# Reordering the first layer, the change of layers and the tail of a two-layer conditioned transformer

### Which function is being tuned?

```python
# layer 0
h = modulate(rmsnorm(x, norm1_w), sh_msa, sc_msa)
q, k, v = split(h @ qkv_w.T)                      # 16 heads of 16
q, k = rope(rmsnorm(q)), rope(rmsnorm(k))
x = x + g_msa * (softmax(q k^T * 16**-0.5) v @ proj_w.T + proj_b)
h2 = modulate(rmsnorm(x, norm2_w), sh_mlp, sc_mlp)
x = x + g_mlp * ((silu(h2 @ w1.T) * (h2 @ w3.T)) @ w2.T)
# layer 1
q, k, v = split(modulate(layernorm(x), sh_msa, sc_msa) @ W_qkv)   # 16 heads of 64
x = x + g_msa * (softmax(q k^T * 64**-0.5) v @ W_out + b_out)
h2 = modulate(layernorm(x), sh_mlp, sc_mlp)
x = x + g_mlp * (gelu(h2 @ W1 + b1) @ W2 + b2)
```

### What was edited?

In the first layer `normalise(n, 0)` goes from step 6 to step 7, behind the maxima and `swiglu(0)`, and `project_first` and `gate_projected` go ahead of the scores and maxima of step 3. At the change of layers (`SEAM` is pass 7, the first layer's last) the first norm of pass 8 is computed in pass 6, turned at step 0 of pass 7, and split in halves at step 2 instead of 4; the twelve pieces of weights are split at other steps; in the last steps of pass 7 the maxima come first on VectorE, and two cast operations go elsewhere. From pass 8 the first layer's last `hidden(4)`, `hidden(5)`, `gate(2)` and `swiglu(2)` go from step 3 to step 4, and the fourth product of values of pass 8 goes from step 0 to step 2. In pass 7 the down product of pass 5 goes to bank `R`, with the turn of `h2` and a query and key product between its halves. In the last two passes the projection and the down products go to ring banks by tiles of 128 tokens, and VectorE does the additions that GpSimd did; the last result is stored in two halves.

```diff
 # TensorE
+                if (n, g) == (SEAM, 1):
+                    pe.wait_ge(dng_ok.sem, dng_ok.at(SEAM - 2, 1))
...
+            def project_last(n):
+                pe.wait_ge(o_ok.sem, o_ok.at(n, UNITS))
+                for t in range(TT):
+                    bank, full = claim(pe, "pj", n, t)
+                    for k in range(KO[1]):
+                        ins = mm(bank[:, 0:D], osb[:, o_tile(n, k), t * P:(t + 1) * P], wo[1][:, k, :], start=(k == 0), stop=(k == KO[1] - 1))
+                    ins.then_inc(full, 1)
...
+            def last_eighth_but_one(n):
+                pe.wait_ge(a_ok.sem, a_ok.at(n, 3))
+                pe.wait_ge(vt_ok.sem, vt_ok.at(n + 1, 2))
+                down_tile(R, 0)
+                turned("h2T", n + 1, xn2, xn2_ok)
+                unit_qk(NB, 1)
+                down_tile(R, 1).then_inc(dnr_full, 1)
...
+            def down_beside(n, m):
+                pe.wait_ge(al_ok.sem, al_ok.at(n, 4))
+                bank, full = claim(pe, "dn", n)
+                for t in range(TT):
+                    for k in range(HID[1]):
+                        if (t, k) == (TT - 1, 2):
+                            turned("h2T", m, xn2, xn2_ok)
+                        ins = down_part(bank, n, t, k, t * D)
+                ins.then_inc(full, 1)
+
+            def down_last(n):
+                for t in range(TT):
+                    bank, full = claim(pe, "dn", n, t)
+                    for k in range(HID[1]):
+                        if t == 0 and k % 2 == 0:
+                            pe.wait_ge(al_ok.sem, al_ok.at(n, k // 2 + 1))
+                        ins = down_part(bank, n, t, k, 0)
+                    ins.then_inc(full, 1)
...
+                    if u == 3:
+                        for m in first(b):
+                            project_first(m)
                     for m, v in unit_at(n, u + 5):     # scores
...
+                    if u == 0 and n == SEAM:
+                        turned("xnT", e, xn, xn_ok)
...
+                        for m in first(d):
+                            if n < NB:
+                                hidden(m, 4)
+                                hidden(m, 5)
+                    if u == 4 and n >= NB:
                         for m in first(d):
                             hidden(m, 4)
                             hidden(m, 5)
 # ScalarE
+                    if (n, u) == (SEAM, 7):
+                        unit_heads(NB, 2)
                     for m, v in unit_at(n, u + 2):
                         for m in second(m):
                             unit_exps(m, v)
...
+                    if u == 1 and n == SEAM:
+                        modulated(e, "xnT", h[:, e % 2, :, :], h_ok, 0)
 # VectorE
+                        for m in second(b):
+                            if m < LAST:
+                                gate_projected(m)
+                            else:
+                                add_last(m)
...
+                            if (n, u) != (SEAM, 7):
+                                normalise_weights(m, w)
...
+                    if (n, u) == (SEAM, 7):
+                        gate_down(d)
                     for m in second(n):
                         keep_turned(m, u)
+                    if (n, u) == (NB, 1):
+                        normalise(b, 1)
...
+                    if (n, u) == (SEAM, 7):
+                        normalise_weights(NB, 0)
+                    if u == 3:
+                        for m in first(b):
+                            gate_projected(m)
                     for m, w in unit_at(n, u + 5):     # maxima
...
+                    if n == SEAM - 1 and u == 4:
+                        norm1_stats(NB)
+                    if n == SEAM - 1 and u == 6:
+                        norm1(NB)
...
+                    if u == 2 and n == SEAM:
+                        halve_tokens(NB)
...
-                        for m in first(n):
-                            normalise(m, 0)
                     if u == 7:
+                        for m in first(b):
+                            swiglu(m, 0)
+                        for m in first(n):
+                            normalise(m, 0)
                         for m in first(f):
                             scale_heads(m, 0)
-                        for m in first(b):
-                            swiglu(m, 0)
 # SyncE, the last pass
+                        for t in range(TT):
+                            sp.wait_ge(yl_ok, t + 1)
+                            sp.dma_start(y_dst[m - NB][:, t, :], X[:, m - NB, t, :]).then_inc(stored, 16)
```

More of the change, by code:

```diff
@@ L32 @@
 RING = 12
+LAST = PASSES - 1
+SEAM = NB - 1
 DVE_CAST = 3
@@ L208, in free_at @@
                 return mod_ab, n + 1
+            if what == "pj" and n == LAST:
+                return pl_ok, i[0] + 1
             if what == "s1":
@@ L497, in hidden_second @@
                     bank, full = R, hid_full.sem
-                    pe.wait_ge(dng_ok.sem, dng_ok.at(n - 1, 1))
+                    if n == NB:
+                        pe.wait_ge(pjg_ok.sem, pjg_ok.at(n, 1))
+                    elif n < LAST:
+                        pe.wait_ge(dng_ok.sem, dng_ok.at(n - 1, 1))
+                    else:
+                        pe.wait_ge(a_ok.sem, a_ok.at(n - 1, 1))
                 else:
@@ L510, in down_first, with down_tile @@
                 bank, full = claim(pe, "dn", n)
[L511 to L514, removed]
+                down_tile(bank, 0)
+                down_tile(bank, 1).then_inc(full, 1)
+            def down_tile(bank, t):
+                for k in range(HID[0]):
+                    ins = mm(bank[:, t * D:(t + 1) * D], hact[:, k, t * P:(t + 1) * P], w2[0][:, k, :], start=(k == 0), stop=(k == HID[0] - 1))
+                return ins
+            def last_eighth_but_one(n):
[5 more added lines that the diff above has]
+                down_tile(R, 1).then_inc(dnr_full, 1)
             def down_second(n, t):
@@ L526, in down_second, with down_part @@
                     ins.then_inc(dn_full.sem, 1)
+            def down_part(bank, n, t, k, to):
+                for e, (x, w) in enumerate([(hact_high, w2_high), (hact_low, w2_high), (hact_high, w2_low)]):
+                    ins = mm(bank[:, to:to + D], x[:, k, t * P:(t + 1) * P], w[:, k, :], start=(k + e == 0), stop=(k + e == HID[1] + 1))
+                return ins
+            def down_beside(n, m):
[15 more added lines that the diff above has]
+                    ins.then_inc(full, 1)
             pe.wait_ge(s_ident, 2)
@@ L560, in _ @@
                             values(m, 2)
-                            values(m, 3)
+                            if m > NB:
+                                values(m, 3)
+                    if u == 2 and n == NB:
+                        values(n, 3)
+                    if u == 0 and n == SEAM:
+                        turned("xnT", e, xn, xn_ok)
                     if u in (1, 2):
                         for m in second(b):
-                            project_second(m, u - 1)
+                            if m < LAST:
+                                project_second(m, u - 1)
+                            elif u == 1:
+                                project_last(m)
                     if u in (3, 4):
                         for m in second(d):
-                            down_second(m, u - 3)
+                            if m < LAST - 1:
+                                down_second(m, u - 3)
+                            elif u == 3 and m < LAST:
+                                down_beside(m, b)
+                            elif u == 3:
+                                down_last(m)
                     if u == 1:
@@ L607, in _ @@
                             maxima_T(m, 0)
[L608 to L611, removed]
+                        if n == SEAM:
+                            last_eighth_but_one(d)
+                        else:
+                            for m in first(b):
+                                turned("h2T", m, xn2, xn2_ok)
+                            for m in first(d):
+                                down_first(m)
                     if u == 7:
@@ L780, in _ @@
                     if u == 5:
+                        if n == SEAM - 1:
+                            spread1(NB)
                         for m in second(b):
@@ L940, in _ @@
                         for m in second(m):
-                            if v != DVE_CAST:
+                            if v != DVE_CAST and (n != SEAM or v == 0):
                                 unit_heads(m, v)
@@ L968, in _ @@
                             keep_values(m, 2)
-                            keep_values(m, 3)
+                            if m > NB:
+                                keep_values(m, 3)
+                    if u == 2 and n == NB:
+                        keep_values(n, 3)
+                    if u == 1 and n == SEAM:
+                        modulated(e, "xnT", h[:, e % 2, :, :], h_ok, 0)
                     if u == 5:
@@ L975, in _ @@
```

(101 more changed lines are left out.)

52 lines of the change are left out of this document (33 added, 19 removed).

### What does the profiler show before the change?

One profiled execution on the slowest core, in us unless ns is written; L12 is line 12 of the kernel. 1 busy time (PEld: TensorE's weight loads), 2 busy tenths in 40 slices (PEclk: granted clock), 3 DMA queues, 4 the chain that ended last, 5 costly groups with the idle time before them and its releaser, 6 DMA issues.

```text
span 918.1 us, 17553 instructions
## 1 busy us (share of the span) xinstructions
PE 823.7 (90%) x6544; PEld 656.4 (71%) x6544; DVE 599.5 (65%) x1432; ACT 458.8 (50%) x1238; POOL 175.6 (19%) x177
## 2 busy tenths in 40 slices
PE   5747789999999978879998999999999999999866
PEld 1335557777677767667887888888888888888756
DVE  4685775968769473665766677766676676766531
ACT  2225455555463454446545655747456465574511
POOL 1221123222232110001100221211212113012242
PEclk9768799999999999889999999999999999999987
DMA  8340000000000000100000201001000010010100
GB/s 305 95 190 2 1 13 2 19 1 19 19 1 19 2 18 17 47 1 2 18 1 1 70 2 36 1 1 35 1 27 10 2 35 1 12 25 1 35 24 11
DMA packets 12546, 25.74 MB, mean 28 GB/s; under 512 B 2040, under 2 KB 7184, under 8 KB 11952
## 3 DMA queue, kind: packets, MB, share of 16 engines
q1 hardware_dynamic: 12464, 24.63, 7.9%
HBM read 22.46 MB, written 2.16 MB: 27 GB/s over the span
## 4 chain that ended last, share of the span: by engine, by line
PE 73%; DVE 16%; ACT 5%; issue 4%; DMA 1%; POOL 0%; SPq 0%; DVEq 0%; POOLq 0%; ACTq 0%
PE T L352 9%; PE T L375 7%; PE V L457 7%; PE R L478 6%; PE T L364 6%; PE T L489 6%; PE R L524 5%; PE T L394 5%; DVE nm L1132 4%; PE T L505 4%; PE T L331 3%; PE T L513 2%; PE T L405 2%; PE R L443 2%; ACT pt L888 2%
## 5 line engine op out<-in xcount | busy, mean ns | idle before, releaser
L898 ACT ACTIVATE pt<-T,negb 128x256 f32<-128x256 f32 x256 | 117.9, 477 | 32.1 <-DVE negb L1141 32.0
L352 PE MATMUL T<-hx,w_high 128*128 128x256 f32 x512 | 108.7, 295 | 3.5 <-ACT pt L898 1.9
L1132 DVE TENSOR_REDUCE nm<-T 128x2 f32<-128x512 f32 x128 | 79.2, 680 | 46.3 <-PE T L405 46.2
L910 ACT COPY osb<-V 128x256 f32<-128x256 f32 x64 | 24.2, 378 | 156.0 <-PE V L457 156.0
L1166 DVE TENSOR_TENSOR qk<-T,qk 128x512 fp32r<-128x512 f32 x64 | 44.2, 691 | 85.5 <-ACT qk L856 85.2
L888 ACT ACTIVATE pt<-T 128x512 f32<-128x512 f32 x128 | 66.1, 603 | 66.9 <-PE T L428 66.9
L1138 DVE TENSOR_REDUCE negm<-T 128x2 f32<-128x512 f32 x128 | 82.2, 684 | 20.8 <-PE T L364 19.8
L489 PE MATMUL T<-h,ffn 128*128 128x256 f32 x384 | 89.7, 388 | 0.4 <-issue 0.4
L352 PEld LDWEIGHTS T<-hx,w_high 128*128 128x128 f32 x512 | 84.9, 193 | 4.0 <-issue 3.8
L489 PEld LDWEIGHTS T<-h,ffn 128*128 128x128 f32 x384 | 72.4, 193 | 11.3 <-issue 0.6
L364 PE MATMUL T<-qk 64*128 64x256 f32 x768 | 63.9, 300 | 13.2 <-DVE qk L1166 13.2
(11 more groups left out here) (164 smaller groups left out, 1744.8 us busy)
## 6 DMA issues: line engine op xcount, KB each, us to landing
g<-gates SPq DMA_DIRECT2D x24, 256.0 KB, 3.4
w_raw<-in_W_qkv SPq DMA_DIRECT2D x1, 3072.0 KB, 10.1
X<-in_x SPq DMA_DIRECT2D x8, 256.0 KB, 10.1
out<-X SPq DMA_DIRECT2D x8, 256.0 KB, 2.3
w_raw<-in_adaT SPq DMA_DIRECT2D x2, 768.0 KB, 6.1
w_raw<-in_W_mod SPq DMA_DIRECT2D x2, 768.0 KB, 9.8
wo<-in_W_out SPq DMA_DIRECT2D x1, 1024.0 KB, 12.2
g<-gates SPq DMA_DIRECT2D x8, 128.0 KB, 2.9
```

The lines of the kernel that those rows point to most:

```text
L352: ins = mm(bank[:, q * NTOK:(q + 1) * NTOK], w[:, k, c:c + P], hx[:, n % 2, x, k, :], start=(k + j == 0), stop=(k + j == FT + 1))
L898: ins = a.activation(weight(n, 2 * u + hh)[:, c], bank[:, c], ACT.Exp, bias=negb[:, u % 2, hh, t:t + 1], scale=SCALE[1], accum_out=rsum[:, ...
L1132: v.tensor_reduce(nm[:, u // 4, :, col], bank[:, :].rearrange("p (t k) -> p t k", t=TT), AX.X, ALU.max, negate=True).then_inc(max_ok.sem, 1)
```

### How fast was the old version?

| | before |
|---|---|
| time, median of 3 runs | 918.65 us (918.64 to 920.29) |
| profiled execution: its own time, its span | 919.91 us, 918.1 us |
| TensorE matmuls busy | 823.7 us (90%) |
| VectorE busy | 599.5 us (65%) |
| ScalarE busy | 458.8 us (50%) |
| GpSimd busy | 175.6 us (19%) |
| chain that ended last | PE 73%, DVE 16%, ACT 5%, issue 4% |

### Faster or slower?

Run time went down by 2.6%.

The changed kernel takes 894.25 us in the median of four runs (892.32 to 896.84), the kernel before 918.64 us (its median with one run more than the three above); the ratio is 0.974 with an interval of 0.970 to 0.978. The profiled execution took 896.84 us over a span of 895.1 us.

A forecast was written before the change was run, and what follows sets the result against it. TensorE was taken to bound the kernel nearly everywhere, leaving only its idle time and low clock to win back. The terms 5 + 9 + 3 + 12 = 29 us, taken as 25, gave 893.7 us, range 882 to 907 us.

The forecast's parts named there:

- First layer: First layer's passes: half the normalisation put behind VectorE's maxima takes most of a 1 us TensorE wait from some six passes; about 5 us.
- Change of layers: Where the first layer gives way to the second: earlier preparation and later products win half of 18.2 us TensorE idle; 9 us.
- Second place: Stretch at 480 to 500 us, where TensorE idles another 2.3 us at clock 0.91; 3 us less.
- Tail: End of the kernel, where nothing hides TensorE's waits: shorter waits, faster matmuls and a halved last addition; together 12 us less.
- down product to last hidden product: Tail: 12.4 us from one down product's start to the second hidden product should become 6 to 7 us; 5.5 us won.
- the gap ahead of the last down product: Tail: the gap from 901.45 to 904.73 closes, since the last down product starts on finished parts; 3.3 us.
- the end behind the last matmul: Tail: the last addition in halves on VectorE gives perhaps 1 us, an estimate without a row.
- faster matmuls: Tail: with less idling ahead of the last down product (8.68 us against 5.99 us before), the clock may stay up; 2 us.
- The slower case: Change of layers: earlier work delays last scores and TensorE waits for unready products; 25 us lost, about 924 us; chance slower 0.05.

### Why was the prediction right in its sum, and wrong in some of its terms?

The time was forecast at 893.7 us and came to 894.25 us. The nearness is luck: two places gained more than forecast, two gained nothing or lost, and 4 us had been taken off the forecast sum of 29 us without a reason. The main causes of the gain are the change of layers and the tail: the traces show 13.4 and 14.9 us less there, mostly idle time of TensorE, and nothing else gained.

**First layer, forecast 5 us less: wrong.** The step was that moving half a normalisation behind the maxima takes away a wait of about 1 us a pass. It took away that wait, and made another: the normalisation (1.9 us) now delays the next maxima, and the scaling of heads beside it takes 3.1 us instead of 2.1 us, since two of its operations now run while GpSimd adds (0.95 and 1.49 us instead of 0.41 us each). TensorE's wait in the pass read closely went from 1.39 us to 2.22 us, at another place, and its clock fell to half right behind it (0.50 over 3.40 us, that is 1.2 GHz). Passes 4 to 6 went from 38.8 to 39.2 us to 40.6 to 40.7 us. With the first layer's old order and all else changed the kernel took 890.06 us, 4.2 us less than the changed kernel. So the first layer lost 4 to 6 us. It is the normalisation's place that lost them: from pass 3 to the end of the first layer the traces take 182.0 us with the old order, 185.9 to 187.2 us with the new one and 182.2 us with the normalisation alone put back. That last kernel's time is still 893.36 us; in its trace the clock in pass 3 was low (0.89, a pass of 40.4 us), and whether that belongs to its order stays open.

The Trainium skill's page "SBUF — State Buffer", section "SBUF: two separate sides", says that a VectorE operation with two inputs in SBUF and a GpSimd operation that reads SBUF take turns on one shared pair of ports, which one holds for its whole instruction. The trace agrees: the two slow operations have two such inputs, and each ends 0.28 us behind the GpSimd operation that it ran beside (215.95 behind 215.67 us, 217.36 behind 217.08 us).

**Change of layers, forecast 9 us less: right way, too small.** The step counted half of TensorE's idle time, 9 us, and nothing for the clock. Measured were 13.4 us. The idle time was sized about right: it fell by 10.2 us, from 19.9 us (130.01 less 110.08) to 9.7 us (116.66 less 106.98), most of it in the waits of the scores for the split heads, 10.9 us in three before and 1.3 us in one after. The clock is the term that was missing: it rose from 0.93 to 0.97, and the busy time of the same matmuls fell by 3.1 us. No single part of the change did it: with VectorE's and ScalarE's old order the place was 6.4 us longer, with the old preparation of pass 8 it was 3.4 us longer, with the dense products in their old steps 3.9 us longer. Each share is uncertain by 1 us or more, since the place took 115.45 to 116.66 us in traces that left it untouched.

**Second place, in pass 9, forecast 3 us less: wrong.** The step was that TensorE's wait there ends when the first layer's last hidden products come a step later. It ended (2.28 us), but waits of 1.85 and 1.09 us came up at other places: the stretch took 68.17 us before and 69.16 us after. With the dense products alone back in their old steps it took 68.21 us, so the move cost about 1 us.

**Tail, forecast 12 us less: right mechanism, clock under-sized.** Measured were 14.9 us; with the tail put back alone the kernel took 907.04 us, 12.8 us more, and its tail 63.52 us against 49.54 us. By terms: down product to last hidden product 12.4 to 7.2 us, so 5.2 us (forecast 5.5 us), with 1.2 us more between the projection and that down product, which the forecast left out; the gap ahead of the last down product 3.3 us (3.3 us); the end behind the last matmul 4.70 to 3.05 us, so 1.65 us (1 us, for which the forecast had no row); and faster matmuls 3.6 us (2 us). That last term was mis-sized: the clock was counted for the last down product alone (8.68 to 6.57 us), but the hidden product ahead of it gained too (7.37 to 5.86 us), since with the waits closed the clock stayed at 1.00 through both.

**The slower case**, 25 us lost at the change of layers through products that aren't ready: the waits left there are 1 to 2 us each; it did not come.

### What carries over to other kernels?

Moving an operation behind one deadline on a busy engine moves it ahead of the next: look up which wait ends there, and what runs on the neighbour engine in the new slot, before counting the gain. Closing TensorE's waits is worth more than the waits themselves where its clock falls behind them, so count the clock for every product that follows, and read it from the granted clock of that stretch. Compare place by place even when the total is as forecast: here a part that costs 4 to 6 us hid in a gain of 24 us.

### What did the runs show of the hardware?

The same wait of TensorE did not always lower its clock. In pass 4, with about 2.1 us of waiting for the maxima, the clock fell behind it in the changed kernel and in the one with the tail put back (0.96 in the mean of the pass, 40.62 and 40.63 us) and stayed at 1.00 in the three kernels with a part of the change of layers put back, which differ from these only in later work (39.34 to 39.36 us). So a forecast can't count this loss for certain, and runs of one kernel may differ by it: the four runs of the changed kernel lie between 892.32 and 896.84 us, those with the first layer's old order between 888.96 and 890.66 us. That these waits are what spreads the runs is not shown; runs of the kernel before, with waits of 1.0 to 1.4 us there but longer ones at the change of layers and in the tail, spread as widely (914.70 to 920.47 us). The Trainium skill's page "TensorE: Matmul & The Clock Gate", section "What's actually happening", says that the clock is halved unless the array has been busy recently, and that at a kernel's start the number of matmuls at the low clock varies between runs. The rows agree: up to the start of pass 3, over work that is the same in these five kernels, they took 110.80 to 114.91 us.

GpSimd's operations were slower beside VectorE's, too: one addition of 128x256 elements took 1.11 us beside two-input operations of VectorE, and the same addition of the other half 0.72 us shortly behind it, beside VectorE's maxima, which read a PSUM bank.
